# Two attention layers with experts: the band mask leaves TensorE, and the score operands go into 64-row and 32-row tiles

**Profile.** The page is one execution under the profiler, slowest core; times in us unless marked ns, Lnnn a source line. Parts: engine busy times, 40 slices in busy tenths (PEclk is TensorE's granted clock), DMA queues, the critical chain, the costliest instruction groups (busy, mean ns, idle before and its releaser), DMA issues.

```text
span 741.4 us, 11535 instructions
## 1 busy us (share of the span) xinstructions
PE 596.7 (80%) x4183; PEld 305.8 (41%) x4183; DVE 435.3 (59%) x907; ACT 346.3 (47%) x757; POOL 110.9 (15%) x64
## 2 busy tenths in 40 slices
PE   0366698999999999385755998898999988898884
PEld 0144365556565656253322332332333333545443
DVE  4846454343434443324469877888798878776322
ACT  1132143333333333264030367677777766657761
POOL 2704700000000000712000000202020203020302
PEclk9956578999999999778555899999999999989997
DMA  9868434314040400107932202020201101000000
GB/s 259 290 140 213 135 47 62 56 22 67 16 63 24 58 17 9 46 11 174 298 124 87 57 3 46 1 47 0 47 1 29 20 14 34 12 8 12 16 7 15
DMA packets 64790, 47.97 MB, mean 65 GB/s; under 512 B 5787, under 2 KB 60699, under 8 KB 64609
## 3 DMA queue, kind: packets, MB, share of 16 engines
q1 hardware_dynamic: 63711, 45.13, 25.6%
q0 software_dynamic: 1024, 2.10, 1.0%
HBM read 28.86 MB, written 18.36 MB: 64 GB/s over the span
## 4 chain that ended last, share of the span: by engine, by line
PE 55%; DVE 19%; issue 8%; DMA 5%; ACT 5%; SPq 4%; another core or an unknown queue 2%; POOL 1%; POOLq 1%; ACTq 0%; DVEq 0%
PE PS L1379 10%; DVE mbuf L895 9%; PE PS L1415 7%; PE PS L1315 4%; PE PS L1430 3%; PE PS L1342 3%; SPq L627 3%; PE PS L1353 3%; PE PS L1345 3%; PE PS L1461 2%; PE PS L1453 2%; DVE xn_tok L806 2%; PE PS L1304 2%; PE PS L1248 2%
## 5 line engine op out<-in xcount | busy, mean ns | idle before, releaser
L895 DVE TENSOR_REDUCE mbuf<-PS 128x2 f32<-128x512 f32 (+1 forms) x384 | 222.3, 620 | 87.2 <-PE PS L1315 64.4
L1138 ACT ACTIVATE PT<-PS 128x512 f32<-128x512 f32 (+1 forms) x384 | 189.5, 545 | 91.6 <-PE PS L1345 48.4
L1379 PE MATMUL PS<-PT,V 128*32 128x160 f32 (+1 forms) x1024 | 89.3, 466 | 0.7 <-ACT PT L1138 0.7
L733 POOL TENSOR_TENSOR ms<-ms,halfneg 128x32 f32<-128x32 f32 x8 | 44.5, 5568 | 301.5 <-DVE ms L972 301.5
L1147 ACT COPY OT<-PS 128x256 f32<-128x256 f32 (+1 forms) x64 | 30.6, 478 | 85.1 <-PE PS L1379 75.5
L922 DVE SCALAR_TENSOR_TENSOR regB<-regB,PS 128x512 f32<-128x512 f32 x23 | 15.8, 687 | 82.2 <-PE PS L1416 82.2
L1304 PE MATMUL PS<-cb 128*128 128x320 bf16 x128 | 41.8, 335 | 16.5 <-DVE mbuf L895 8.4
L1415 PE MATMUL PS<-regA,regB 128*128 x92 | 53.0, 658 | 0.5 <-issue 0.4
L1389 PE MATMUL PS<-cf,OT 128*128 128x128 f32 x192 | 34.3, 288 | 19.1 <-issue 8.8
L1315 PE MATMUL PS<-xn_tok,xnT 50*128 50x256 bf16 x192 | 30.0, 316 | 23.5 <-DVE mbuf L895 17.2
L1315 PE MATMUL PS<-Kst,Qst 50*128 50x256 bf16 x320 | 40.0, 280 | 8.3 <-DVE mbuf L895 8.2
(11 more groups left out here) (180 smaller groups left out, 924.2 us busy)
## 6 DMA issues: line engine op xcount, KB each, us to landing
regA<-in_w SPq DMA_DIRECT2D x4, 1024.0 KB, 10.5
Q<-parts SPq DMA_DIRECT2D x8, 384.0 KB
K<-attn_tok SPq DMA_DIRECT2D x8, 384.0 KB
Qst<-Q SPq DMA_DIRECT2D x6, 384.0 KB
Kst<-K SPq DMA_DIRECT2D x6, 384.0 KB
regA<-in_w SPq DMA_DIRECT2D x4, 512.0 KB, 10.0
Q<-parts SPq DMA_DIRECT2D x8, 256.0 KB
K<-attn_tok SPq DMA_DIRECT2D x8, 256.0 KB
```

What stands on the lines that cost most here:

```text
L895: e.tensor_reduce(dst, bankA[s][:, 0:2 * w].rearrange("p (q n) -> p q n", q=2), AX.X, ALU.max).then_inc(out["A"], 1)
L1138: e.activation(pt[:, w * s:w * (s + 1)], bankB[s][:, 0:w], ACT.Exp).then_inc(out["B"], 1)
L1379: op = e.matmul(to, V[:, TPB * b + k, VW * h:VW * h + 32], rhs, start=k == 0, stop=k == 1, skip_group_check=True)
```

**Old kernel.**

- median of three runs: 744.84 us (743.95 to 745.45)
- profiled execution, its own time: 743.17 us
- its span: 741.4 us
- mean granted TensorE clock: 0.891
- busy TensorE / VectorE / ScalarE / GpSimd: 596.7 / 435.3 / 346.3 / 110.9 us
- chain that ended last, by engine: PE 55%, DVE 19%, issue 8%, DMA 5%, ACT 5%

**Task.**

```python
# layer 0 attention: 16 heads of 8 features, window 32
scores = einsum('bnxhd,bnyhd->bnhxy', q, kb)            # q scaled by 1/sqrt(8)
scores = where(abs(key - query) <= 32 and in range, scores, -inf)
attn = einsum('bnhxy,bnyhd->bnxhd', softmax(scores), vb)
# layer 1 attention: 32 score heads of 4 features over all 256 tokens, 16 value heads of 8
scores = einsum('bhtd,bhsd->bhts', q, k)                # q scaled by 1/sqrt(4)
aw = softmax(scores).reshape(B, 16, 2, T, T)
aw = aw[:, :, 0] - lam * aw[:, :, 1]
attn = einsum('bhts,bhsd->bhtd', aw, v)                 # then an RMS norm and the product with Wo
```

**Patch.** In layer 0 the mask matmuls are gone. In `first`, VectorE adds the band (now f32, in cf) to the scores in the bank and takes the maximum in one instruction for each query tile (four of 160 columns a unit, where two reduces of 320 were). In `second`, the exponential is taken of unmasked values, and GpSimd sets what lies outside the band in PT to zero with two `affine_select` instructions a unit; `values` waits for the second of them. The stacks have half the columns: the two heads of a layer-0 unit lie in rows 0 to 63 and 64 to 127, and layer 1's heads in four tiles of 32 rows, with 24 rows of scores and 26 with the maxima as the contraction. In layer 1 the matmuls of `second` for unit n and of `first` for unit n + 23 are issued alternately; 23 is odd, so the two units use different row tiles. Layer 1 has its own stacks, one of them a buffer of its own and two over xnT and xn_tok, whose filling with -1 is one memset; VectorE fills the others at the start.

```diff
-SCORE_ROWS = (66, 50)
+PARTS = (2, 4)
+ROWS = (TERMS * HD0, TERMS * HD1)
+MINUS_ONES = float(np.array([0xBF80BF80], np.uint32).view(np.float32)[0])
...
-LEAD = tuple(u + n for u, n in zip(UNITS, (4, 6)))
+LEAD = tuple(u + n for u, n in zip(UNITS, (4, 7)))
...
-def constants_masks():
+def band():
     p = np.arange(P)[:, None]
     c = np.arange(NX)[None, :]
-    mask = [np.where(np.abs(c - p) <= WINDOW, 0.0, -BIG), np.where(np.abs(c - WINDOW - p) <= WINDOW, 0.0, -BIG)]
...
+                    L == 0 or loaded == 0 or ("refill",) in said) and (
...
-        Qst = [sb(f"Qst{i}", [P, H, SEQ], BF16)[:, :, :] for i in range(2)]
-        Kst = [sb(f"Kst{i}", [P, H, SEQ], BF16)[:, :, :] for i in range(2)]
-        Qst.append(xnT[:, :].bitcast(BF16).rearrange("p (h n) -> p h n", h=H))
-        Kst.append(xn_tok[:, :, :].bitcast(BF16).rearrange("p t c -> p (t c)").rearrange("p (h n) -> p h n", h=H))
+
+        HB = H // 2
+        Qst = [[sb(f"Qst{i}", [P, HB, SEQ], BF16)[:, :, :] for i in range(3)], [sb("Qst3", [P, HB, SEQ], BF16)[:, :, :]]]
+        Kst = [[sb(f"Kst{i}", [P, HB, SEQ], BF16)[:, :, :] for i in range(3)], [sb("Kst3", [P, HB, SEQ], BF16)[:, :, :]]]
+        over_q = xnT[:, :].bitcast(BF16).rearrange("p (i h n) -> p i h n", i=2, h=HB)
+        over_k = xn_tok[:, :, :].bitcast(BF16).rearrange("p t c -> p (t c)").rearrange("p (i h n) -> p i h n", i=2, h=HB)
+        Qst[1] += [over_q[:, i, :, :] for i in range(2)]
+        Kst[1] += [over_k[:, i, :, :] for i in range(2)]
...
             def stack(L, b):
-                i = (b + 2 * L) % 3
-                rows, kA = TERMS * (HD0, HD1)[L], SCORE_ROWS[L]
-                e.wait_ge(zero_xs, zero_all)
+                i, rows, pitch = b % 3, ROWS[L], P // PARTS[L]
                 e.wait_ge(terms[0], 48 * (4 * L + b // 2 + 1))
                 e.wait_ge(terms[1], 48 * (4 * L + b // 2 + 1))
-                e.wait_ge(stacks_set, 4 if i < 2 else 6)
-                at_ = attention_slots.index((L, b)) - 3
-                if at_ >= 0:
-                    before_L, before_b = attention_slots[at_]
-                    e.wait_ge(full["B"], 2 * use["B", ("second", before_L, UNITS[before_L] * (before_b + 1) - 1)] + 2)
-                for src, dst in ((Q6[L], Qst[i]), (K6[L], Kst[i])):
-                    for r in range(HALVES[L]):
-                        v = src[b // 2, :, :, b % 2, :].rearrange("t (d r h) n -> (t d) r h n", r=HALVES[L], h=H)[:, r, :, :]
-                        e.dma_start(dst[64 * r:64 * r + rows, :, :], v).then_inc(ld_stack[i], 16)
-                if L == 1 and b < 3:
-                    e.dma_start(Qst[i][rows:kA, :, :], Zd.rearrange("a b -> (a b)")[0:empty * H * SEQ].rearrange(
-                        "(r h n) -> r h n", r=empty, h=H)).then_inc(ld_stack[i], 16)
+                if L == 0 or i == 0:
+                    e.wait_ge(minus_set, 1)
+                else:
+                    e.wait_ge(refilled, 1)
+                if b >= 3:
+                    e.wait_ge(full["B"], 2 * use["B", ("second", L, UNITS[L] * (b - 2) - 1)] + 2)
+                for src, dst in ((Q6[L], Qst[L][i]), (K6[L], Kst[L][i])):
+                    for r in range(PARTS[L]):
+                        v = src[b // 2, :, :, b % 2, :].rearrange("t (d r h) n -> (t d) r h n", r=PARTS[L], h=HB)[:, r, :, :]
+                        e.dma_start(dst[pitch * r:pitch * r + rows, :, :], v).then_inc(ld_stack[L][i], 16)
 
             def place_max(L, b):
                 i, k_ = b % 2, ("M", "V")[L]
-                hh, kA = HALVES[L] * H, SCORE_ROWS[L]
+                hh, pitch = HALVES[L] * H, P // PARTS[L]
                 e.wait_ge(out[k_], use[k_, ("place_max", L, b)] + 1)
                 for k in range(2):
                     e.dma_start(Mx[L][b, k, :, :], MTs[i][32 * k:32 * k + hh, :]).then_inc(ld_max[i], 16)
                 e.wait_ge(ld_max[i], max_total["out", L, b])
-                Q = Qst[(b + 2 * L) % 3]
-                for r in range(HALVES[L]):
-                    e.dma_start(Q[64 * r + kA:64 * r + kA + 2, :, :], Mx[L][b, :, H * r:H * (r + 1), :]).then_inc(
-                        ld_max[i], 16)
+                for r in range(PARTS[L]):
+                    at_ = pitch * r + ROWS[L]
+                    e.dma_start(Qst[L][b % 3][at_:at_ + 2, :, :], Mx[L][b, :, HB * r:HB * (r + 1), :]).then_inc(ld_max[i], 16)
...
-            def fill_stacks():
-                for i in range(2):
-                    e.memset(Qst[i], 0.0).then_inc(stacks_set, 1)
-                    e.memset(Kst[i], -1.0).then_inc(stacks_set, 1)
-
...
-                e.memset(Qst[2], 0.0).then_inc(stacks_set, 1)
-                e.memset(Kst[2], -1.0).then_inc(stacks_set, 1)
+                e.memset(xn_tok[:, :, :], MINUS_ONES).then_inc(refilled, 1)
+
+            def second(L, n):
+                if L:
+                    return
+                me = "second", L, n
+                v = PT[pt_of[me] % N_PT][:, 0:4 * NX].rearrange("p (s k n) -> p s k n", s=2, k=2)
+                above, below = v[:, :, :, WINDOW + 1:], v[:, :, :, 0:P - 1]
+                e.wait_ge(out["B"], 2 * use["B", me] + 2)
+                e.affine_select(below, below, [[0, 2], [-WINDOW, 2], [1, P - 1]], ALU.is_ge, 0.0, base=WINDOW,
+                                channel_multiplier=-1).then_inc(below_cut, 1)
+                e.wait_ge(below_cut, n + 1)
+                e.affine_select(above, above, [[0, 2], [WINDOW, 2], [-1, P - 1]], ALU.is_ge, 0.0, base=-1,
+                                channel_multiplier=1).then_inc(cut, 1)
...
+            for k in Kst[0] + Kst[1][0:1]:
+                op = e.memset(k.bitcast(F32).rearrange("p h n -> p (h n)"), MINUS_ONES)
+            op.then_inc(minus_set, 1)
...
             def first(L, n):
                 b, u = divmod(n, UNITS[L])
-                i, w = b % 2, (NX, SEQ)[L]
+                i = b % 2
                 for s in range(2):
-                    dst = mbuf[i][:, :, (HEADS_A_UNIT[L] * u + s, H * s + u)[L]]
                     e.wait_ge(full["A"], 2 * use["A", ("first", L, n)] + s + 1)
-                    e.tensor_reduce(dst, bankA[s][:, 0:2 * w].rearrange("p (q n) -> p q n", q=2), AX.X, ALU.max).then_inc(
-                        out["A"], 1)
+                    if L == 0:
+                        for q in range(TPB):
+                            v = bankA[s][:, NX * q:NX * (q + 1)]
+                            op = e.tensor_tensor_reduce(v, v, bandf[:, NX * q:NX * (q + 1)], 1.0, -2 * BIG, ALU.add, ALU.max,
+                                                        mbuf[i][:, q, HB * s + u:HB * s + u + 1])
+                    else:
+                        dst = mbuf[i][:, :, HB * (2 * (u % 2) + s) + u // 2]
+                        op = e.tensor_reduce(dst, bankA[s].rearrange("p (q n) -> p q n", q=2), AX.X, ALU.max)
+                    op.then_inc(out["A"], 1)
...
             def first(L, n):
+                if L == 1 and n >= LEAD[1]:
+                    return
                 b, u = divmod(n, UNITS[L])
-                i = (b + 2 * L) % 3
-                Q, K, kA = Qst[i], Kst[i], SCORE_ROWS[L]
+                if u == 0:
+                    e.wait_ge(ld_stack[L][b % 3], stack_total[L, b])
+                alone = L == 1
+                for s, q in [(0, 0), (0, 1), (1, 0), (1, 1)] if alone else [(0, 0), (1, 0), (0, 1), (1, 1)]:
+                    scores(L, n, s, q)
+
+            def scores(L, n, s, q):
+                b, u = divmod(n, UNITS[L])
+                Q, K, w = Qst[L][b % 3], Kst[L][b % 3], (NX, SEQ)[L]
+                r0, col = ((0, u), (64 * (u % 2), u // 2))[L]
+                at_row, k0 = r0 + P // PARTS[L] * s, q * (SEQ - w)
+                rows = slice(at_row, at_row + ROWS[L])
                 at_ = 2 * use["A", ("first", L, n)]
-                if u == 0:
-                    e.wait_ge(ld_stack[i], stack_total[L, b])
-                if L == 0:
-                    for s in range(2):
-                        h = 2 * u + s
-                        if at_:
-                            e.wait_ge(out["A"], at_ - 1 + s)
-                        e.matmul(bankA[s][:, 0:2 * NX], identb, maskb, start=True, stop=False, skip_group_check=True)
-                        for q in range(TPB):
-                            k0 = q * (SEQ - NX)
-                            op = e.matmul(bankA[s][:, NX * q:NX * (q + 1)], Q[0:kA, h, P * q:P * (q + 1)],
-                                          K[0:kA, h, k0:k0 + NX], start=False, stop=q == 1, skip_group_check=True)
-                        op.then_inc(full["A"], 1)
-                    return
-                alone = n < LEAD[1]
-                for r, q in [(0, 0), (0, 1), (1, 0), (1, 1)] if alone else [(0, 0), (1, 0), (0, 1), (1, 1)]:
-                    if q == 0 and at_:
-                        e.wait_ge(out["A"], at_ - 1 + r)
-                    op = e.matmul(bankA[r][:, SEQ * q:SEQ * (q + 1)], Q[64 * r:64 * r + kA, u, P * q:P * (q + 1)],
```

(113 more changed lines are left out.)

9 lines of the change are left out of this document (1 added, 8 removed).

**Forecast.** TensorE was taken to bound layer 0's stage, with VectorE soon the limit in layer 1. The sum was 744.8 - 30 - 6 + 8 - 10 = 707 us, 8 times in 10 between 687 and 737.

**Outcome.** Slower: a run takes 3.3% more time than it did.

The changed kernel took 772.96 us (median of ten runs, 766.78 to 779.87) where the kernel before, in the same rounds, took 745.53 us. The ratio is 1.033, 95% interval 1.029 to 1.038: 27 us slower, where 707 us was forecast. The profiled execution took 769.03 us with a span of 767.2 us; that of before had a span of 741.4 us. The mean granted clock of TensorE fell from 0.891 to 0.795.

The account below looks back on a forecast made before the run.

Parts of the forecast that it names:

- about 10 us from four row tiles: Layer 1: what VectorE's share and the coupling of the passes leave of a 28 us ceiling, about 10 us less.
- the ceiling: Layer 1: eight 160-column matmuls take 0.45 us in two tiles, 0.22 in four; over 128 units at most 28 us.
- 36 us less for masks and tiles: Layer 0: no mask matmuls and heads side by side save 30 us in the packed stage, 6 us elsewhere.
- 8 back: Layer 0: values waiting for the select, and the expert chain whose waits attention filled, give back perhaps 8 us.
- 6 had been counted: Layer 0: the other 27 units, where the clock is low or TensorE waits anyway, save 6 us.
- the packed stage: Layer 0, where TensorE is busy 39.31 of 40 us: 37 units at 0.8 us less each, 30 us less.
- the way to a slower kernel: Layer 0: GpSimd selects over strided pieces take some 2.5 us, 5 us a unit, giving 800 us; slower: 0.11.

**Why the prediction was wrong.**

**The main cause: a number that was read as harmless.** The forecast said that layer 1 would gain about 10 us from four row tiles, at most 28, and put no price on the lead, the number of units between a unit's first pass and its second, which went from 22 to 23. That term, taken as nothing without a reason, is the step that failed: the lead alone, in the kernel before, cost as much as the whole change lost. In this kernel the lead fixes in which slot of the timetable each step falls. One unit more put the storing of the row maxima between two other uses of the same PSUM bank (PSUM is where TensorE's results lie), and put the experts' two gelu products on VectorE into the slot of the attention's division. TensorE then stood idle for 1.47 us, and for 1.21 and 0.81 us, in each sequence of 16 units (layer 1 has eight), and the granted clock was at 0.50 behind each, mostly for 3 to 4 us. A sequence took 44.1 us for 39.4 and layer 1 lost 35.5 us. That this is the cause is shown from both sides: the kernel before with the lead alone changed took 772.47 us, 4.1% more than itself, and the changed kernel with the two steps moved back to their slots, lead and tiles kept, took 740.02 us, 0.7% less than before. With the maxima alone moved it took 759.22 us: that step gave back 14 us by the medians (6 by the ratios), the experts' steps behind it 19 (24 by the ratios). No run moved the experts' steps alone.

**The clock about doubled the price of a wait.** The forecast took the clock of 1.00 in the stage before as given. The idle times are 3.5 us a sequence, of which the kernel before had 1.1 already; the loss was 4.7 us a sequence, so about half of it is new idle time; the other half, by subtraction, goes with matmuls at half rate, such as 16 values matmuls that took 3.52 us for 1.93. The Trainium skill, in "TensorE: Matmul & The Clock Gate", Part 1, says that the engine's clock is halved or full by how busy it has been; this case's trace agrees, with a clock of 1.00 in every microsecond from 440 to 620 us before and stretches at 0.50 behind the new gaps. But a gap of 1.1 us alone did not bring it down in the kernel before. With the steps back in their slots the clock still fell five times from 440 to 620 us, and layer 1 took 307.2 us for 295.8, at a mean clock of 0.89 for 0.97. Why it fell there stays open. That TensorE has less to do with its passes in four tiles is argued, not shown: the one run that added work also added mode switches and took 839.48 us, and with the lead of 22, where the alternating passes shared two tiles and TensorE was busy 74.8 of the 80 us from 500 to 580 (75.1 before), the clock fell six times all the same. In both runs that had the old tiles and a lead of 23 it fell only behind the new waits.

**Four tiles in layer 1: the ceiling was of the wrong engine.** The forecast took 0.22 us a unit off TensorE. With the slots right and at full clock, TensorE was busy 36.25 of 40 us where it had been 37.55, but ScalarE did 61 instructions both times: what TensorE saved went into its waits. A sequence at full clock took 38.7 us for 39.4, which would be an estimated 6 us in layer 1's 128 units, where 10 were counted; the lower clock took more than that, since layer 1 as a whole got 11.4 us longer. The same alternation in two tiles, by a lead of 22, took 756.84 us for 740.02, so once the passes alternate the overlap seems to be needed. The alternate issue itself changed little: without it the changed kernel took 768.23 us for 772.96, within the two intervals, and in the kernel before, at a lead of 23, it took 773.27 us with it and 772.47 without.

**Layer 0: the right direction, and much less of it.** The forecast was 36 us less for masks and tiles and 8 back, so 28; at the start of layer 1 the changed kernel was 10.6 us ahead. The experts of layer 0 ended 17.2 us earlier. 12.1 us of that came before their first tile, where 6 had been counted (with the mask on TensorE again that lead was gone), and 6.6 us were given back on the way to layer 1, where the clock from 280 to 320 us was 0.53, where it had been 0.83. In the packed stage 30 us were expected and 5.1 came. The mask matmuls (one ahead of each bank's scores, so two a pass) were sized right: one took 0.139 us from start to start, and the 18.7 us of them in 20 expert tiles (130 to 282 us) went. The tiles were not. A pass was to fall from 0.57 us to 0.15 or 0.2; in the timeline after it is

```profile
204.08 0.60 PE L1435 MATMUL PS<-cf,regB 128*128 128x128 f32 x4
204.61 0.31 PE L1338 MATMUL PS<-Qst,Kst 50*128 50x160 bf16 x4
204.76 0.39 PE L1324 MATMUL PS<-Kst,Qst 48*128 48x160 bf16 x4
205.09 0.44 PE L1401 MATMUL PS<-cf,OT 128*128 128x128 f32 x2
...
209.86 0.31 PE L1338 MATMUL PS<-Qst,Kst 50*128 50x160 bf16 x4
210.10 0.33 PE L1420 MATMUL PS<-cf,regB 128*128 128x128 f32 x1
```

The two heads do run side by side, 0.15 us a pass (204.61 to 204.76). But each change between row tiles and full height costs about 0.1 us. A pass by itself took 0.24 us (209.86 to 210.10), and two behind one another 0.43 us, median of 42 and of 14. Ahead of a pass the last of the four L1435 took 0.205 us to the next start, where it takes 0.109 otherwise. Without its masks a pass of before is 0.29 us, so for a pass by itself the tiles gave next to nothing. The Trainium skill, in "TensorEngine Tiling (Array Packing)", Key Properties, says that a change of the tiling mode, not of the tile alone, drains the engine; these starts agree, with 0.1 us at each change of height and some 3 ns between the two tiles. The rest went into waits that the mask matmuls had filled: from 120 to 280 us TensorE was idle 12.3 us, where it had been 3.1, most of it ahead of the experts' transposes. An expert tile took 7.1 us for 7.6, and the first one, now before 120 us and at a clock of 0.50, took 12.0 us for 8.7. The mask back on TensorE in 64-row tiles, with four such switches a pass, took 817.55 us.

**What held.** GpSimd's selects were no limit: 0.66 us each, where 1.16 was assumed and 2.5 was named as the way to a slower kernel. VectorE's four masked maxima took 1.23 us a unit for the 1.2 estimated, and fitted. The chance of 0.11 for a slower kernel rested on the selects alone, so the side was missed together with its reason.

**What to carry to other kernels.**

Where one list orders all engines, a change of a lead, a depth or a delay by one moves every step behind it against the others: write the list out before and after, and look for slots in which two users of a bank, or two long steps of one engine, now meet. Try the number alone in the old kernel before the rest of a change is judged. In a stage where TensorE is near its full load a wait of 1.5 to 2 us may cost as much again in half-clock matmuls, so read the clock in windows of 1 us behind each gap. Small row tiles paid here in runs (0.43 us for two passes together) and hardly at all for a pass by itself (0.24 us and up to 0.1 us ahead of it, for 0.29): between full-height matmuls every change of mode takes its share.

**What the chip showed that was not expected.**

- A change between 32- or 64-row tiles and a full-height matmul cost about 0.1 us each way: 0.21 us from start to start for 256 columns that take 0.11, 0.205 us for a full-height matmul of 0.109 us ahead of a 64-row pass, and with four changes in it a pass of 0.90 us for one of 0.57.
- A fused add and maximum over 160 columns on VectorE is two overlapping instructions, 357 and 143 ns, and a new one could start every 0.28 us (1.23 us for the four of a unit); the two plain maxima over 320 columns that they replace took 0.89 us.
- Adding TensorE work did not raise the clock: with two filler matmuls a unit it was 0.91, 0.85 and 0.81 in the windows of 40 us from 540 to 660 us (0.91, 0.87 and 0.85 without them), and the kernel took 839.48 us, 12% more than before. The fillers brought changes of mode with them, so this does not say what work without them would do.
- Waits of about one size did not always bring the clock down: with the lead alone changed the clock fell behind the 1.65 us wait and not behind the pair of 1.00 and 0.81 us, while in the changed kernel it fell behind both (1.47, and 1.21 and 0.81 us).
